# Attention stage: a fifth buffer for exponentials, four for S4 pieces, and exponential loads issued by ScalarE

**Profile.** One profiled execution on the slowest core, in us unless ns is written; L12 is line 12 of the kernel. 1 busy time (PEld: TensorE's weight loads), 2 busy tenths in 40 slices (PEclk: granted clock), 3 DMA queues, 4 the chain that ended last, 5 costly groups with the idle time before them and its releaser, 6 DMA issues.

```text
span 2402.8 us, 62635 instructions
## 1 busy us (share of the span) xinstructions
PE 2323.1 (97%) x24536; PEld 1944.3 (81%) x24536; DVE 1716.0 (71%) x2734; ACT 1130.2 (47%) x1821; POOL 142.4 (6%) x114
## 2 busy tenths in 40 slices
PE   7999999999999999898989899999999999999999
PEld 6888887666666666677767789999998888899999
DVE  7987866676776667677768777767676666766666
ACT  6634443445545554554445454554554444433332
POOL 2311111111110000000000000000000000000000
PEclk9999999999999999999999999999999999999999
DMA  7799998899886878878978988988989898899997
GB/s 277 243 366 331 359 347 303 260 270 269 280 269 215 261 255 264 262 248 268 321 241 279 317 303 320 335 297 337 329 308 344 307 342 311 325 346 386 370 380 288
DMA packets 292890, 728.95 MB, mean 303 GB/s; under 512 B 76832, under 2 KB 109856, under 8 KB 260000
## 3 DMA queue, kind: packets, MB, share of 16 engines
q1 hardware_dynamic: 292480, 726.52, 87.1%
q10 hardware_dynamic: 288, 0.79, 0.1%
HBM read 576.73 MB, written 138.41 MB: 298 GB/s over the span
## 4 chain that ended last, share of the span: by engine, by line
PE 77%; DVE 8%; DMA 6%; issue 5%; ACT 2%; SPq 1%; POOL 1%; DVEq 0%; POOLq 0%; ACTq 0%
PE acc L861 9%; PE acc L864 7%; PE acc L866 7%; PE acc L865 7%; PE acc L886 6%; PE acc L890 6%; PE acc L889 6%; PE acc L862 5%; PE acc L876 4%; PE acc L878 4%; PE acc L879 4%; DMA ready<-left 3%; PE psS L1102 2%; PE psS L1104 2%; PE psS L1103 2%
## 5 line engine op out<-in xcount | busy, mean ns | idle before, releaser
L864 PE MATMUL acc<-right,ahi 128*128 128x258 f16 x1536 | 424.8, 277 | 15.6 <-DVE alo L1877 13.1
L866 PE MATMUL acc<-right,alo 128*128 128x258 f16 x1536 | 424.5, 276 | 0.0
L865 PE MATMUL acc<-right,ahi 128*128 128x256 f16 x1536 | 423.8, 276 | 0.0
L886 PE MATMUL acc<-left,ahi 128*128 128x128 f16 x1536 | 270.6, 219 | 7.5 <-DVE alo L1590 7.5
L889 PE MATMUL acc<-left,ahi 128*128 128x128 f16 x1536 | 270.5, 219 | 0.1
L890 PE MATMUL acc<-left,alo 128*128 128x128 f16 x1536 | 270.5, 219 | 0.0
L1877 DVE SCALAR_TENSOR_TENSOR alo<-en,ahi 128x512 f16<-128x512 f32 x256 | 175.0, 683 | 46.1 <-ACT ahi L1477 46.1
L864 PEld LDWEIGHTS acc<-right,ahi 128*128 128x128 f16 x1536 | 152.1, 99 | 50.9 <-DVE alo L1877 20.6
L1477 ACT ACTIVATE ahi<-en 128x512 f16<-128x512 f32 x256 | 158.8, 624 | 57.1 <-DVE en L1862 53.6
L861 PE MATMUL acc<-left,en 128*128 128x512 f16 x512 | 180.2, 379 | 0.0
L861 PE MATMUL acc<-left,ahi 128*128 128x512 f16 x512 | 180.2, 379 | 0.0
(11 more groups left out here) (240 smaller groups left out, 6545.6 us busy)
## 6 DMA issues: line engine op xcount, KB each, us to landing
adj<-in_adj_t SPq DMA_DIRECT2D x192, 512.0 KB, 5.9
adj<-ready SPq DMA_DIRECT2D x96, 1024.0 KB, 7.4
en<-ready SPq DMA_DIRECT2D x96, 1024.0 KB, 7.5
adj<-in_adj_t SPq DMA_DIRECT2D x32, 1024.0 KB, 8.2
en<-in_adj_t SPq DMA_DIRECT2D x32, 1024.0 KB, 8.8
en<-ready SPq DMA_DIRECT2D x64, 512.0 KB, 5.4
sent<-en SPq DMA_DIRECT2D x112, 256.0 KB, 5.2
en<-sent SPq DMA_DIRECT2D x56, 512.0 KB, 6.6
```

Of the source, the lines that this page charges most:

```text
L864: nc.tensor.matmul(acc[:, b, 0:n], hi, m[:, jb, 0:n], start=first, stop=False)
L865: nc.tensor.matmul(acc[:, b, 0:F], hi, m[:, jb, LO:LO + F], start=False, stop=False)
L866: return nc.tensor.matmul(acc[:, b, 0:n], lo, m[:, jb, 0:n], start=False, stop=last)
L886: nc.tensor.matmul(to, hi[:, rows], bhi[:, cols], start=first and i % 2 == 0 and b == 0 and k == 0, stop=False, skip_group_check=True)
```

**Old kernel.**

| | before |
|---|---|
| time, median of 3 runs (lowest to highest) | 2400.11 us (2399.8 to 2400.21) |
| the profiled execution's own time | 2404.61 us |
| its span in the profile | 2402.8 us |
| TensorE (PE) busy, share of the span | 2323.1 us, 97% |
| VectorE (DVE) busy | 1716.0 us, 71% |
| ScalarE (ACT) busy | 1130.2 us, 47% |
| DMA moved, mean rate | 728.95 MB, 303 GB/s |
| load of one half of exponentials `en<-sent`, 56 of 512 KB | 6.6 us to landing, median |
| store of one S4 piece `ready<-left` in the stage, 64 of 256 KB | 7.1 us to landing, median |

**Computes.**

```python
h = relu(layernorm(x)); x = x + L0(h, adj)      # pass 0
h = relu(layernorm(x)); x = x + L1(h, adj)      # passes 1 (its products) and 2: attention
h = relu(layernorm(x)); x = x + L2(h, adj)      # pass 3
h = relu(layernorm(x)); x = x + L3(h, adj)      # passes 4 and 5

def L1(x, adj, weight, bias):                    # x: 4096 x 256, adj: 4096 x 4096
    h = x @ weight
    h_norm = h / norm(h, rows)
    sim = h_norm @ h_norm.T                      # symmetric, and so is exp(sim)
    attn = softmax(sim + log(adj + 1e-8), axis=1)
    return attn @ h + bias
```

**Patch.**

- The exponentials have five slots, taken in order of least recent use: the four of `expo` and one in `left`, where the later passes' operand of groups 6 and 7 will stand; the last 8 halves use four.
- `out4` has four buffers; in the last group, two.
- An S4 piece is stored at even `H` (n >= 6) in place of odd `H` (n >= 7), and the load of a sum that follows it goes with it.
- SyncE stores the exponentials of half `H - 3` after the load of the adjacency, in place of half `H - 4` before it.
- The loads of returned exponentials are issued by ScalarE, three halves ahead of its own place, in place of SyncE.
- Semaphores of sent and returned exponentials go by `H % 8` in place of `H % 4`.
- From the second group on, the epilogue of the group before has some steps at earlier blocks (`h` at 14 in place of 17, `x` at 7 for 8, `stats` at 9 for 11).
- ScalarE waits, before it writes the operands of groups 6 and 7 of the next pass, until the memory shared with the slot and the buffers is free.

```diff
         gap = (NG - 1) * SLOTS
-        out4 = [left[:, gap + i * QUAD:gap + (i + 1) * QUAD].bitcast(f16) for i in range(2)]
-        s2_early = [left[:, gap - (2 - i) * QUAD:gap - (1 - i) * QUAD] for i in range(2)]
-        s2_turns = [own2[:, 0, :], own2[:, 1, :], left[:, gap + 2 * QUAD:gap + 3 * QUAD]]
+        end = NG * SLOTS
+        out4 = [left[:, end - (5 - i) * QUAD:end - (4 - i) * QUAD].bitcast(f16) for i in range(4)]
+        s2_early = [left[:, 5 * SLOTS + i * QUAD:5 * SLOTS + (i + 1) * QUAD] for i in range(2)]
+        s2_turns = [own2[:, 0, :], own2[:, 1, :], left[:, end - QUAD:end]]
+        exp_slots = [expo[:, i, :] for i in range(4)] + [left[:, 6 * SLOTS:6 * SLOTS + HALF * GR]]
...
+        EXP_SLOT, EXP_BEFORE = [], []
+        for n in range(NG * NH):
+            last = {s: m for m, s in enumerate(EXP_SLOT)}
+            s = min(range(5 if n < NG * NH - GB * HALF else 4), key=lambda s: last.get(s, s - 5))
+            EXP_SLOT.append(s)
+            EXP_BEFORE.append(last.get(s))
+        EXTRA_LAST = max(n for n in range(NG * NH) if EXP_SLOT[n] == 4)
...
         def exp_slot_free(eng, g, H):
 
-            g, H = (g, H - 4) if H >= 4 else (g - 1, H - 4 + NH)
-            if g < 0:
-
-                if H % 4 == 3:
+            before = EXP_BEFORE[g * NH + H]
+            if before is None:
+
+                s = EXP_SLOT[g * NH + H]
+                if s == 4:
+                    eng.wait_ge(x_stored, 16 * 4)
+                elif s == 3:
                     eng.wait_ge(acc_ready, at(ALL, ATT - 1, NG - 1, GB, GB))
                 else:
-                    eng.wait_ge(chunk_done, at(PLAIN, ATT - 1, NG - 1, NC - 1, 5 + H % 4))
+                    eng.wait_ge(chunk_done, at(PLAIN, ATT - 1, NG - 1, NC - 1, 5 + s))
                 return
+            g, H = divmod(before, NH)
...
+        S4_LONG = (NG - 1) * NC
+
+        def s4_slot(n):
+
+            return n % 4 if n < S4_LONG else 2 + n % 2
+
+        def s4_before(n):
+
+            m = n - 1
+            while m >= 0 and s4_slot(m) != s4_slot(n):
+                m -= 1
+            return m
...
                 sp.dma_start(adj[:, c % 2, cols], adj_t[row:row + P, cols]).then_inc(half_loaded[H % 4], 16)
-                if not computed(g, HALF * H):
-                    exp_slot_free(sp, g, H)
-
-                    for a in range(2):
-                        sp.wait_ge(exp_sent[(2 * g + a) % 4], 32 * sent_no(c, 2 * g + a))
-                    rows = sent_rows(c, g) + H % 2 * P
-                    sp.dma_start(expo[:, H % 4, :], sent[rows:rows + P, :]).then_inc(exp_back[H % 4], 16)
...
-                if H % 2 == 1 and n >= 7:
-                    store_s4((n - 7) // 2)
-                    if 5 <= (n - 7) // 2 + 3:
-                        load_s2((n - 7) // 2 + 3)
+                if H % 2 == 0 and n >= 6:
+                    store_s4((n - 6) // 2)
+                    if 5 <= (n - 6) // 2 + 3:
+                        load_s2((n - 6) // 2 + 3)
...
-                            before = (g, H - 4) if H >= 4 else (g - 1, H - 4 + NH)
+                            att_half(g, H)
+                            before = (g, H - 3) if H >= 3 else (g - 1, H - 3 + NH)
                             if before[0] >= 0 and is_sent(*before):
                                 send(*before)
-                            att_half(g, H)
                             att_extra(g, H)
...
                 act.wait_ge(s4_made, n + 1)
-                if n >= 2:
-                    act.wait_ge(s4_stored[n % 2], 16 * (n // 2))
+                m = s4_before(n)
+                if m >= 0:
+                    act.wait_ge(s4_stored[m % 4], 16 * (m // 4 + 1))
                 else:
                     act.wait_ge(x_stored, 16 * 6)
...
-                        if g == NG - 1:
-                            for i in range(2):
-                                act.wait_ge(s4_stored[i], 16 * NG * NC // 2)
+                        if g == NG - 2:
+                            act.wait_ge(sim_ready, (EXTRA_LAST + 1) * HALF)
+                            for i in range(4):
+                                act.wait_ge(s4_stored[i], 16 * S4_LONG // 4)
+                        elif g == NG - 1:
+                            for i in range(4):
+                                act.wait_ge(s4_stored[i], 16 * NG * NC // 4)
...
-                          {2: ["ev"], 17: ["h"], 26: ["W0"], 27: ["W1"], 29: ["W2"]}]
+                          {2: ["ev"], 14: ["h"], 26: ["W0"], 27: ["W1"], 29: ["W2"]}]
...
+            def fetch_exp(g, H):
+
+                exp_slot_free(act, g, H)
+                for a in range(2):
+                    act.wait_ge(exp_sent[(2 * g + a) % 8], 32 * sent_no(H // 2, 2 * g + a))
+                rows = sent_rows(H // 2, g) + H % 2 * P
+                act.dma_start(exp_slot(g, H), sent[rows:rows + P, :]).then_inc(exp_back[H % 8], 16)
...
                         hi_of_numerators(g - 1, NB - 1)
+                    if j % HALF == 0:
+                        H = j // HALF + 3
+                        after = (g, H) if H < NH else (g + 1, H - NH)
+                        if after[0] < NG and not computed(after[0], HALF * after[1]):
+                            fetch_exp(*after)
...
-                          {4: ["epi"], 8: ["x"], 11: ["stats"], 17: ["h"], 26: ["W0"], 27: ["W1"], 29: ["W2"]}]
+                          {4: ["epi"], 7: ["x"], 9: ["stats"], 14: ["h"], 26: ["W0"], 27: ["W1"], 29: ["W2"]}]
```

More of the change, by code:

```diff
@@ L208, in build @@
         half_loaded = [sem(f"half_loaded{q}") for q in range(4)]
-        exp_sent = [sem(f"exp_sent{q}") for q in range(4)]
-        exp_back = [sem(f"exp_back{q}") for q in range(4)]
+        exp_sent = [sem(f"exp_sent{q}") for q in range(8)]
+        exp_back = [sem(f"exp_back{q}") for q in range(8)]
         stored = sem("stored")
@@ L274, in build @@
         s4_split = sem("s4_split")
-        s4_stored = [sem(f"s4_stored{i}") for i in range(2)]
+        s4_stored = [sem(f"s4_stored{i}") for i in range(4)]
         x_stored = sem("x_stored")
@@ L384, in sent_no, with exp_slot @@
         def sent_no(g, H):
-            return sum(is_sent(a, b) and b % 4 == H % 4 and (a, b) <= (g, H) for a in range(NG) for b in range(NH))
+            return sum(is_sent(a, b) and b % 8 == H % 8 and (a, b) <= (g, H) for a in range(NG) for b in range(NH))
         def back_no(g, H):
-            return sum(not computed(a, HALF * b) and b % 4 == H % 4 and (a, b) <= (g, H)
+            return sum(not computed(a, HALF * b) and b % 8 == H % 8 and (a, b) <= (g, H)
                        for a in range(NG) for b in range(NH))
-        def exp_slot_free(eng, g, H):
-            g, H = (g, H - 4) if H >= 4 else (g - 1, H - 4 + NH)
-            if g < 0:
-                if H % 4 == 3:
+        EXP_SLOT, EXP_BEFORE = [], []
[5 more added lines that the diff above has]
+        EXTRA_LAST = max(n for n in range(NG * NH) if EXP_SLOT[n] == 4)
+        def exp_slot(g, H):
+            return exp_slots[EXP_SLOT[g * NH + H]]
+        def exp_slot_free(eng, g, H):
+            before = EXP_BEFORE[g * NH + H]
[4 more added lines that the diff above has]
+                elif s == 3:
                     eng.wait_ge(acc_ready, at(ALL, ATT - 1, NG - 1, GB, GB))
                 else:
-                    eng.wait_ge(chunk_done, at(PLAIN, ATT - 1, NG - 1, NC - 1, 5 + H % 4))
+                    eng.wait_ge(chunk_done, at(PLAIN, ATT - 1, NG - 1, NC - 1, 5 + s))
                 return
+            g, H = divmod(before, NH)
             if computed(g, HALF * H):
@@ L406, in exp_slot_free, with exp_of @@
                 if is_sent(g, H):
-                    eng.wait_ge(exp_sent[H % 4], 32 * sent_no(g, H))
+                    eng.wait_ge(exp_sent[H % 8], 32 * sent_no(g, H))
             else:
                 eng.wait_ge(sim_ready, g * NB + HALF * (H + 1))
-        def exp_of(j):
-            return expo[:, j // HALF % 4, j % HALF * GR:(j % HALF + 1) * GR]
+        def exp_of(g, j):
+            return exp_slot(g, j // HALF)[:, j % HALF * GR:(j % HALF + 1) * GR]
+        S4_LONG = (NG - 1) * NC
[6 more added lines that the diff above has]
+            return m
         def sent_rows(g, c):
@@ L505, in store_s4 @@
                 sp.wait_ge(s4_split, n + 1)
-                sp.dma_start(ready[n * P:(n + 1) * P, 6 * QUAD:8 * QUAD], out4[n % 2]).then_inc(s4_stored[n % 2], 16)
+                sp.dma_start(ready[n * P:(n + 1) * P, 6 * QUAD:8 * QUAD], out4[s4_slot(n)]).then_inc(s4_stored[n % 4], 16)
             def send_x(p, g):
@@ L557, in load_fresh @@
                         if c == 6:
-                            for i in range(2):
-                                sp.wait_ge(s4_stored[i], 16 * NG * NC // 2)
+                            for i in range(4):
+                                sp.wait_ge(s4_stored[i], 16 * NG * NC // 4)
                             sp.wait_ge(small_ready, at(SMALL, 1, NG - 1, 2, 2))
@@ L670, in send @@
```

(30 more changed lines are left out.)

**After the run.** Run time went down by 1.3%.

| | before | after |
|---|---|---|
| time, median | 2399.95 us (2394.8 to 2400.21, 4 runs) | 2366.98 us (2365.6 to 2372.95, 4 runs) |
| ratio to before, 95% interval | | 0.9872 [0.9851, 0.9894] |
| span of the profiled execution | 2402.8 us | 2371.1 us |
| TensorE products of the attention stage, first to last start | 752.0 to 1398.8 us | 752.1 to 1366.2 us |

The kernel is 33.0 us faster by the medians. Both profiled executions are the longest of their kernel, 2404.61 us before and 2372.95 us after, 31.7 us apart. The first product of attention starts at the same time and the last one 32.6 us earlier; the span is 31.7 us shorter. So all of it comes from this stage.

What follows compares the result with a forecast made beforehand. TensorE was taken to set the attention stage's pace, held back by ScalarE's S4 store waits; about 24 us of idle time and 6 us of clock would return, 2400 - 30 = 2370 us, range 2355 to 2391 us.

Steps and rivals of the forecast that it cites:

- The split of the sum: Attention stage: the 30 us gain was about 24 us of TensorE idle time plus 6 us of clock.
- 24 us of TensorE's idle time: Attention stage: about 24 of the 48 us that TensorE stands idle would come back.
- 6 us of clock: Attention stage: 6 of some 13 us lost to the granted clock falling from 1.00 to 0.96 would come back.
- ScalarE's wait for the S4 store: Attention stage: ScalarE waits 121.3 us in 34 places before overwriting S4 buffers; nearly all of it should go.
- the buffers would end it: S4 output: four buffers until the last group, with stores half a chunk earlier, would remove nearly the whole 121.3 us.
- the last group would keep its loss: Last group: S4 has two buffers again, so part of the last slices' loss stays; no separate size given.
- the 20.1 us that TensorE waited for returned exponentials: Attention stage: this TensorE wait should shrink, not vanish, as transfers stay and DMA engines are 0.8 busy.
- 12.8% through the landing of S4 stores: Chain of waits in the attention stage: this share, 82 us, runs through the landing of those stores.
- who issues: Loads of exponentials leave SyncE, whose chain they waited behind; ScalarE, half idle, gets 56 added issues.
- The danger named in the forecast: ScalarE, issuing loads, blocks in order and delays exponentials and numerators, net cost some 15 us: 2415 us; chance of slower 0.06.

Runs made afterwards that it cites:

- its control: Kernel before with its 23 transposing transfers on SyncE replaced by plain copies of the same 512 KB: 2390.45 us.
- the two moves without memory: Kernel before with plain copies, S4 stored at even H and exponentials stored one half earlier, four slots and two S4 buffers kept: 2371.03 us.

**Why the prediction was right in the time and only partly right in the cause.**

**The main cause.** The change ended two kinds of wait on landing stores, and the one that was worth more was SyncE's, though the other was longer. Before, SyncE stored a half of exponentials and then waited for that store to land, because its next load went into the same slot: 96.3 us in 24 waits, before loads for the first four halves (eight blocks) of a group. Everything that it issues, loads and S4 stores, came late by that. With only the exponential side of the change (fifth slot, earlier stores, earlier steps of the epilogue, loads left on SyncE) SyncE's wait fell from 89.0 to 6.0 us, and the kernel took 2366.2 us against 2390.5 us for its control: 24 us. With only more buffers for S4 it took 2378.6 us, 11.9 us less, and with only the S4 store issued earlier 2379.2 us, 11.3 us less. Both sides together, again with the loads on SyncE, took 2356.3 us: 34.1 us, near the sum of 24.3 and 11.3. These runs had plain copies in place of the transposing transfers, and there the full change gave 29.8 us, on the kernel itself 33.0.

The place agrees. In the first eight blocks of the groups, whose loads stand behind these waits of SyncE, TensorE's idle time fell from 33.3 to 6.9 us; in all later blocks together it was 16.0 and is 18.7 us. That also speaks against a rival. SyncE waited another 60.0 us, in 8 places, for rows of `h` that it was to transpose, and the earlier epilogue ended that wait; but it stood in the later blocks, where no idle time was won. The epilogue wasn't moved by itself, so this rests on the place alone. Of the 24 us, what the fifth slot gave and what the earlier store gave was not separated in full: with the exponentials only stored earlier, in four slots, the kernel took 2382.9 us (7.5 us less). The exponential side also halved ScalarE's wait for S4 stores, from 93.6 to 46.2 us, so part of its 24 us came by that way.

**The time.** 2370 us was forecast, with 2355 to 2391 us around it; 2366.98 us was measured. The split of the sum held as well: 24 us of TensorE's idle time were to come back and 23.6 did; 6 us of clock, and 9.0 did (mean granted clock 0.98 before, 0.99 after; the four slices from 920 to 1240 us that had 0.98 now have 1.00, with fewer stops of TensorE in them). That is partly luck. The forecast gave no working for taking 24 of the 48 us, and it reached them by way of a wait that alone was worth half of that.

**Right: ScalarE's wait for the S4 store would go.** 121.3 us became 8.6 us, one wait in a disturbance of all transfers, and VectorE's wait behind it fell from 46.1 to 6.7 us.

**Wrong: that this wait was the main thing, and that the buffers would end it.** This is the step that failed. The forecast put the idle time of TensorE down to ScalarE's 121.3 us of waiting for S4 buffers. Taken away nearly alone (93.6 us became 16.0 or 17.3 us), the wait is worth 11 to 12 us, a third or a little more of the gain, because TensorE then waits for returned exponentials instead (8.4 us became 21.5 us with four buffers). And the change has two remedies for it: in the kernel after, going back to two buffers cost nothing (2359.8 against 2360.6 us), since the store is already issued half a chunk earlier. The forecast that the last group would keep its loss because it has two buffers fell by the same run; with two buffers all through, ScalarE waited 2.4 us in the whole stage.

**Mis-sized: the exponentials.** The forecast took the 20.1 us that TensorE waited for returned exponentials as the size of that side and had them shrink. They fell to 4.7 us, but the side was worth more, about 24 us: SyncE's blocks delay all that it issues, and show up under other names. The waits of SyncE's own queue would have shown 96.3 us in 24 places; they weren't read before the forecast. But the chain of waits that it did read had them too: beside 12.8% through the landing of S4 stores it named 6.3% of the stage, some 40 us, through the landing of stored exponentials, and the forecast passed over that share.

**Beside the point: who issues.** ScalarE was to relieve SyncE of the loads. With the loads given back to SyncE, and all else kept, the kernel took 2356.3 us, not slower than with ScalarE (2360.6 us). The Trainium skill, DMA: Bandwidth & Descriptors, section "Issuing engines are not separate DMA queues", says that DMAs run on the same 16 DMA engines and interleave, whichever engine started them, and that starting them from several engines saves only the time of issuing. These runs agree: the loads took 7.2 us to landing (median) from ScalarE's queue and 8.0 us from SyncE's, and the kernel was no slower with all on SyncE. The danger named in the forecast, ScalarE held in order by its own waits (2415 us), didn't come about: with loads three halves ahead into a fifth slot, ScalarE waits for sent exponentials to land only 3.5 us, in 3 places.

**Why a wait can hold unrelated transfers.** Before the change SyncE issued nothing for 5.5 us, between 985.12 and 990.66 us, though the store of exponentials, the load of adjacency and the S4 store that came next have nothing to do with the landing it waited for. The Trainium skill, DMA: Bandwidth & Descriptors, section "Anatomy of one DMA — SWDGE (gpsimd) path", states that a DMA engine doesn't wait on semaphores; the wait is made on the issuing sequencer before dispatch. The trace agrees: the wait stands in SyncE's own queue, and the S4 store behind two such waits went out at 996.86 us.

**What to carry to other kernels.**

Read the waits of the issuing engine's own queue before you name a cause: a store followed at once by a load into the same slot stops everything behind it until it has landed, here 4 us each time on average, and its cost shows under the waits of other engines. Look also at where in a loop the bottleneck stands idle: two causes that a sum over the stage mixes can lie in different blocks. Before you add a buffer, try to issue the store that frees it earlier: two blocks earlier did here what two more buffers did, and the two moves without memory gave 19.4 of the 34 us to be had. And when several waits stand in line, a wait of 94 us on an engine beside the bottleneck was worth 12 us; only undoing each part by itself shows the price.

**What the runs showed of the hardware that was not expected.**

- A transposing transfer holds SyncE as it is issued: 1.3 to 3.1 us for `hT` and up to 3.9 us for `gnT` before, and 1.9 to 4.5 us for `hT` after, against about 0.5 us for a plain copy. The time to landing was 4.5 us (median, `hT`, before) and is 3.1 us with plain copies. With plain copies the kernel before took 9.5 us less and the kernel after 6.4 us less; whether issue time, or the transfers themselves, make that difference wasn't tried.
- Once in the profiled execution after, every transfer that SyncE or ScalarE issued in some 12 us (from 1325.0 to 1336.7 us) took 13.2 to 16.0 us to land, while the DMA engines showed as busy and moved 98 GB/s (278 GB/s is the mean of the stage). The first of them was a transposing transfer. Before, no transfer issued between 760 and 1370 us took over 11.1 us. The cause is open.
- The loads of exponentials took about as long from ScalarE's queue (7.1 us median to landing) as from SyncE's before (6.6 us), with the DMA engines 0.88 busy in the stage after and 0.81 before.
